# Q and K of the narrow heads whole from ScalarE, rounded and split on GpSimd, with one normalisation moved to GpSimd

### What is the reference?

```python
qkv = x @ w_qkv + b_qkv
q, k, v = jnp.split(qkv, 3, axis=-1)
sa = mha(q, k, v) @ w_so + b_so            # 16 heads of 8, scores / sqrt(8)
x = layer_norm(x + sa, ln_g, ln_b)         # "self-attention 1" and its normalisation
qc = x @ w_q + b_q
kc = y @ w_k + b_k
vc = y @ w_v + b_v
ca = mha(qc, kc, vc) @ w_co + b_co
x = layer_norm(x + ca, ln_g, ln_b)
h = jax.nn.relu(x @ w1 + b1)
h = jax.nn.relu(h @ w2 + b2)
x = layer_norm(x + h @ w3 + b3, ln_g, ln_b)
```

### Which lines change?

ScalarE writes the whole Q and K (biased, Q scaled) instead of their rounded parts. GpSimd makes the rounded part by a copy and then the rest by a subtraction. VectorE's two whole-tile operations are gone, and the PSUM bank is released by ScalarE's alone. The normalisation after self-attention 1 (NM for the first four batch entries) is done by GpSimd in four tiles at the slot of its first half; cross-attention's stays on VectorE.

```diff
-        def pool_split(pool, whole, high, low_tile, high_tile, whole_tile, done, bb):
+        def pool_split(pool, whole, high, low_tile, high_tile, whole_tile, done, bb, placed):
             pool.wait_ge(whole, bb + 1)
+            wait(pool, placed, 32 * bb)
+            nc.gpsimd.tensor_copy(high_tile.bitcast(F32R), whole_tile).then_inc(high, 1)
             pool.wait_ge(high, bb + 1)
             nc.gpsimd.tensor_tensor(low_tile.bitcast(F32R), whole_tile, high_tile, ALU.subtract).then_inc(done, 1)
...
-                pool_split(pool, q_whole, q_high, q_dense[2], q_dense[1], q_dense[0], q_low, i)
+                pool_split(pool, q_whole, q_high, q_dense[2], q_dense[1], q_dense[0], q_low, i, q_stored)
...
+            if kind == "NM" and i < B and n == 0:
+                k = 4
+                pool.wait_ge(rstd_ready, nrm(k) + i + 1)
+                for q in range(QT):
+                    last = nc.gpsimd.tensor_scalar(xn[:, i, q, :], x[:, i, q, :], mv[:, i % 2, q, 0:1], rstd[:, i % 2, q:q + 1],
+                                                   ALU.subtract, ALU.mult)
+                last.then_inc(xn_ready, 1)
...
             if kind == "QP":
-                pe.wait_ge(q_high, i + 1)
                 pe.wait_ge(q_whole, i + 1)
...
             if kind == "QE":
+                wait(act, q_low, i)
                 if i:
-                    act.wait_ge(q_stored, 32 * i)
                     act.wait_ge(misc_full, MISC_FULL["QP", i])
...
-                nc.scalar.activation(q_dense[1].bitcast(F32R), q_from(i)[:, :], ACT.Identity, bias=cols[:, c:c + 1],
-                                     scale=s1).then_inc(q_high, 1)
+                nc.scalar.activation(q_dense[0], q_from(i)[:, :], ACT.Identity, bias=cols[:, c:c + 1], scale=s1).then_inc(q_whole, 1)
...
-            if kind == "QF":
-                dve.wait_ge(q_high, i + 1)
-                wait(dve, q_low, i)
-                c = C_SQ[i // B]
-                nc.vector.tensor_scalar(q_dense[0], q_from(i)[:, :], s1, cols[:, c:c + 1], ALU.mult, ALU.add).then_inc(q_whole, 1)
...
-            if kind == "NM":
+            if kind == "NM" and i >= B:
                 dve_norm_of(dve, k, b, (0, 1) if n == 0 else (2, 3))
```

More of the change, by code:

```diff
@@ L790, in pool_narrow @@
             if kind == "QL":
-                pool_split(pool, q_whole, q_high, q_dense[2], q_dense[1], q_dense[0], q_low, i)
+                pool_split(pool, q_whole, q_high, q_dense[2], q_dense[1], q_dense[0], q_low, i, q_stored)
             if kind == "KL":
-                pool_split(pool, k_whole, k_high, k_dense[2], k_dense[1], k_dense[0], k_low, i)
+                pool_split(pool, k_whole, k_high, k_dense[2], k_dense[1], k_dense[0], k_low, i, k_stored)
             if kind == "M":
@@ L991, in misc_read @@
             if kind == "QP":
-                pe.wait_ge(q_high, i + 1)
                 pe.wait_ge(q_whole, i + 1)
             if kind == "KP":
-                pe.wait_ge(k_high, i + 1)
                 pe.wait_ge(k_whole, i + 1)
@@ L1365, in act_narrow @@
                 c = C_SQ[i // B]
-                nc.scalar.activation(q_dense[1].bitcast(F32R), q_from(i)[:, :], ACT.Identity, bias=cols[:, c:c + 1],
-                                     scale=s1).then_inc(q_high, 1)
+                nc.scalar.activation(q_dense[0], q_from(i)[:, :], ACT.Identity, bias=cols[:, c:c + 1], scale=s1).then_inc(q_whole, 1)
             if kind == "KE":
+                wait(act, k_low, i)
                 if i:
-                    act.wait_ge(k_stored, 32 * i)
                     act.wait_ge(misc_full, MISC_FULL["KP", i])
@@ L1374, in act_narrow @@
                 c = C_BK[0]
-                nc.scalar.activation(k_dense[1].bitcast(F32R), k_from(i)[:, :], ACT.Identity, bias=cols[:, c:c + 1]).then_inc(k_high, 1)
+                nc.scalar.activation(k_dense[0], k_from(i)[:, :], ACT.Identity, bias=cols[:, c:c + 1]).then_inc(k_whole, 1)
             if kind == "VE":
```

### What does the profiler show before the change?

The page is one execution under the profiler, slowest core; times in us unless marked ns, Lnnn a source line. Parts: engine busy times, 40 slices in busy tenths (PEclk is TensorE's granted clock), DMA queues, the critical chain, the costliest instruction groups (busy, mean ns, idle before and its releaser), DMA issues.

```text
span 1148.7 us, 18796 instructions
## 1 busy us (share of the span) xinstructions
PE 1075.9 (94%) x6508; PEld 678.1 (59%) x6508; DVE 772.6 (67%) x1325; ACT 677.3 (59%) x1452; POOL 480.9 (42%) x431
## 2 busy tenths in 40 slices
PE   2699999999999999999999999999999998999896
PEld 1466666666666666777666666644344333554785
DVE  4587777777777777446665753378899983765433
ACT  2477777777777777334444442327777776666230
POOL 4376677666666666224432323130120121336333
PEclk9899999999999999999999999999999999999999
DMA  4321111111211111100100000341303022220000
GB/s 131 60 52 38 38 37 38 37 38 40 49 43 38 38 37 37 47 1 1 47 1 2 1 1 1 91 126 38 92 11 83 1 51 44 57 47 1 1 10 28
DMA packets 34283, 44.04 MB, mean 38 GB/s; under 512 B 10287, under 2 KB 16751, under 8 KB 34192
## 3 DMA queue, kind: packets, MB, share of 16 engines
q1 hardware_dynamic: 33184, 39.33, 14.7%
q0 software_dynamic: 1008, 3.53, 1.0%
HBM read 18.40 MB, written 7.66 MB: 23 GB/s over the span
## 4 chain that ended last, share of the span: by engine, by line
PE 79%; DVE 7%; issue 4%; ACT 4%; SPq 2%; POOL 2%; DMA 1%; POOLq 0%; DVEq 0%; ACTq 0%
PE out_bank L916 10%; PE pt_bank L905 10%; PE score_pair L898 10%; PE score_pair L1154 6%; PE out_bank L1098 6%; PE pt_bank L1077 3%; PE score_pair L1286 3%; PE proj_bank L885 2%; PE score_pair L945 2%; PE proj_bank L935 2%; PE score_pair L1054 2%; PE out_bank L962 2%; PE proj_bank L874 2%; PE proj_bank L879 2%; PE pt_bank L952 2%
## 5 line engine op out<-in xcount | busy, mean ns | idle before, releaser
L737 POOL TENSOR_TENSOR arena<-arena,rden 128x1024 f32<-128x1024 f32 x128 | 240.7, 1894 | 167.7 <-DVE rden L1501 167.7
L1566 DVE TENSOR_REDUCE nmax<-score_pair 128x2 f32<-128x1024 f32 (+1 forms) x160 | 179.6, 1134 | 34.5 <-PE score_pair L1058 19.4
L1316 ACT ACTIVATE arena<-score_pair,nmax 128x512 f32<-128x512 f32 x256 | 175.4, 698 | 1.6 <-DVE nmax L1497 0.8
L898 PE MATMUL score_pair<-k_turn,split 128*128 128x512 f32 x512 | 161.3, 427 | 15.0 <-DMA k_turn<-split 12.9
L1497 DVE TENSOR_REDUCE nmax<-score_pair 128x2 f32<-128x1024 f32 x128 | 153.1, 1217 | 14.9 <-PE score_pair L898 13.8
L905 PEld LDWEIGHTS pt_bank<-ident,arena 128*128 128x128 f32 x1024 | 117.6, 141 | 64.7 <-issue 47.3
L1389 ACT ACTIVATE arena<-pt_bank 128x512 f32<-128x512 f32 (+1 forms) x214 | 122.3, 597 | 46.9 <-PE proj_bank L1077 17.2
L905 PE MATMUL pt_bank<-ident,arena 128*128 128x128 f32 x1024 | 146.9, 276 | 1.0 <-ACT pt_sb L1320 0.7
L1504 DVE COPY pt_sb<-pt_bank 128x512 f32<-128x512 f32 x128 | 88.5, 691 | 83.1 <-PE pt_bank L905 82.9
L916 PE MATMUL out_bank<-pt_sb,v_sb 128*64 128x512 f32 x512 | 124.0, 605 | 0.0
L898 PEld LDWEIGHTS score_pair<-k_turn,split 128*128 128x128 f32 x512 | 86.2, 193 | 28.2 <-issue 14.4
(11 more groups left out here) (236 smaller groups left out, 1965.1 us busy)
## 6 DMA issues: line engine op xcount, KB each, us to landing
k_turn<-split SPq DMA_DIRECT2D x128, 128.0 KB, 2.3
split<-rows_q SPq DMA_DIRECT2D x96, 64.0 KB
rows_q<-dense SPq DMA_DIRECT2D x16, 256.0 KB, 2.0
k_turn<-rows_k SPq DMA_DIRECT2D x48, 64.0 KB
rows_k<-dense SPq DMA_DIRECT2D x8, 256.0 KB, 2.7
x<-in_x SPq DMA_DIRECT2D x4, 256.0 KB, 3.5
wo_sb<-in_L_xattn_wo POOLq DMA_DIRECT2D x2, 512.0 KB, 5.1
arena<-in_L_xattn_w POOLq DMA_DIRECT2D x1, 1024.0 KB, 6.3
```

The source lines that it names most:

```text
L737: nc.gpsimd.tensor_tensor(pair, pair, bcast(inverse, [P, 2, S]), ALU.mult).then_inc(deep_probs, 1)
L898: last = nc.tensor.matmul(score_bank[n % 4], q_pair[h][:, a, q * P:(q + 1) * P], kk[:, a, :], start=m == 0, stop=m == 1)
L1316: nc.scalar.activation(probs_deep[:, a, n, :], score_bank[n % 4], ACT.Exp, bias=nmax[:, a, n:n + 1], accum_out=den[:, a, n:n + 1]).then_in ...
L1566: nc.vector.reduce_max(dst, src, AX.X, negate=True).then_inc(top_ready, 1)
```

### How long did it take before?

| | before |
|---|---|
| time, median of 3 runs | 1155.76 us (1155.74 to 1161.8) |
| the profiled execution: its own time, its span | 1150.51 us, 1148.7 us |
| busy over the span: PE, DVE, ACT, POOL | 94%, 67%, 59%, 42% |
| chain that ended last: PE, DVE, issue, ACT | 79%, 7%, 4%, 4% |
| VectorE's normalisation tile (L1652) from 770 to 950 us | 12 of 128x128, mean 339 ns |
| Q's whole part on VectorE (L1549) | first at 759.4, then 807.9, 858.9 us |

### What was expected?

The prediction took TensorE to bound self-attention 1, with VectorE second, and expected nothing in cross-attention or the feed-forward before. From 1155.8 us it took off 3 us, giving about 1152.8 us, between 1147 and 1158.5.

### Faster or slower?

Slower: a run takes 0.71% more time than it did.

The changed kernel takes 1166.24 us (median of 20 runs, 1155.71 to 1171.19), the kernel before 1157.1 us beside it (20 runs, 1151.0 to 1165.04). The ratio is 1.0071, with a 95% interval of 1.005 to 1.0091: slower by some 8 us. A second set of 12 runs later gave 1.0047 (1.0015 to 1.0079), some 5 us. The profiled execution is the fastest of the 20: 1155.71 us, span 1154.0 us (before 1150.51 and 1148.7).

The account below looks back on a forecast made before the run.

Parts of the forecast that it names:

- TensorE sets the pace in self-attention 1: Self-attention 1, about 752 to 960 us: TensorE is busy 29.38 to 29.54 of every 30 us, VectorE second at 26.6 to 27.4.
- the gain, 3 us from TensorE's idle time and the late maxima behind K: Self-attention 1: TensorE wins back 3 us over the three later batch elements, from recorded idle time and maxima late behind K.
- a normalisation tile on GpSimd at 0.46 us: Normalisation after self-attention 1: each of four tiles costs GpSimd an estimated 0.46 us, as a 128x128 operation, 1.8 us in all.
- The rounding copy: Split of Q and K: GpSimd's added copy before each subtraction of 1.28 us takes about 0.61 us.
- in cross-attention VectorE isn't the limit, and I expect nothing: Cross-attention, and the feed-forward before it: VectorE is not the limit there, so no change in time was expected.
- the sign: Whole kernel: 3 us faster expected; chances 0.27 for faster by over 0.5%, 0.63 for within 0.5%, 0.10 for slower.
- the strongest way to slower: Self-attention 1: a normalisation tile costs GpSimd 1.28 us, transposes of four batch elements wait over 2 us each; about 1162 us.
- these stores: Q and K of self-attention 1: stored up to a microsecond later, but wanted only tens of microseconds after.

### Why was the prediction wrong?

**Main cause.** The kernel became slower, 1166.24 against 1157.1 us (ratio 1.0071, 1.005 to 1.0091), and the part of it that every profile of the changed kernel shows is one place at the change from self- to cross-attention. There the normalisation of the last batch element, now 3.1 us on GpSimd, stands in one queue with the split of a Q (1.9 us), two residual operations (2.5 us) and the split of the row maxima. The maxima come 2.2 us late, TensorE waits 3.0 us instead of 1.2, its granted clock is 0.58 and 0.57 over the next 8 us, and what follows from the start of GpSimd's last fill of the cross-attention keys to the end, 165.1 us before, takes 170.1. With this one normalisation put back on VectorE it took 164.8 us, with the residual operations moved behind the maxima 164.8 us, and with two filler products that kept TensorE busy in the wait 167.1 us. These are profiles of single executions; what the medians show of it is under what stays open.

**Step: "TensorE sets the pace in self-attention 1".** Right, and it should have been carried through. VectorE's busy time fell by about 1 us in 30, and its waiting for score products doubled from 13.3 to 26.1 us.

**Step: the gain, 3 us from TensorE's idle time and the late maxima behind K.** Failed: self-attention 1 took 231.8 us against 231.3. TensorE's recorded idle time of 0.5 us in 30 was counted as if VectorE caused it; of the 4.7 us that TensorE stood from 770 to 950 us before, the table of waits names the operations taken off VectorE for 1.1 us and ScalarE for 1.4 us. The waits of its weight loads for row maxima hardly fell, from 4.9 to 4.6 us. And the normalisation gave back more: over those 180 us the transposes of its output waited 0.4 us before and 1.5 us after.

**Step: a normalisation tile on GpSimd at 0.46 us, by the row of a 128x128 operation, 1.8 us for four.** Mis-sized: it took 0.796 us, 3.1 us for four, where VectorE needs 0.34 us a tile. The rounding copy was right (0.61 us).
The Trainium skill, GPSIMD Engine Reference, section Engine selection, puts operations with two inputs at about half of VectorE's speed and those with one at roughly line rate; here the one with a tile and two column operands took 2.3 times VectorE's time, so taken as an operation with one input it differs from that rule, and it lies nearer to the rule for two.

**Step: "in cross-attention VectorE isn't the limit, and I expect nothing".** This is the step that cost the sign. It asked who is the limit and not who is waited for next. The last of the four normalisations falls into the steps in which cross-attention has begun, where TensorE already waited 1.2 us for GpSimd's split of the maxima. What is put ahead of that split in GpSimd's order can lengthen that wait: here the maxima came 2.2 us later, and it went from 1.2 to 3.0 us.

**Step: the strongest way to slower, transposes of four batch elements each waiting 2 us, about 1162 us.** The direction and nearly the size were right, the mechanism was not: with GpSimd at 0.8 us a tile the four transposes together waited 2.4 us, 0.9 before, and the loss came from one element, through work queued behind its normalisation.

**Left out altogether: TensorE's clock.** After the wait 8 us ran at a granted clock of 0.58 and 0.57, a mix of its two levels of 1.2 and 2.4 GHz. That is 2.8 of the 5.0 us, and the filler products, with which the maxima were as late but the clock stayed at 1.00, won 3.0 us back.
The Trainium skill, TensorE: Matmul & The Clock Gate, section What's actually happening, says that the clock follows how busy the engine has been lately; the trace agrees, as it fell behind 4 us with 0.99 us of work and, at an equally late start but with fillers in the wait, stayed at 1.00.

**What stays open.** The 5.0 us are 0.4% of the kernel. The second set of the changed kernel, 1.0047, holds little more; the first, 1.0071, leaves some 3 us that no profile accounts for. In some executions TensorE also waits 2 to 6 us at the start of self-attention 1, by inference for the transfers that place the first Q and K, with the low clock behind it. The kernel before has that wait too (3.3 us in one of its two profiles). The prediction took these stores to come up to a microsecond later at no cost; the change starts the first placement 1.6 us later, and whether that makes the wait more frequent was neither shown nor excluded. The ratios of the mended kernels (1.0021 with one normalisation back, 1.0027 with the residual moved, 1.0004 with the residual moved and the first Q and K split as before) all include 1 in their intervals. One ratio speaks against a plain sum: with only the first Q and K split as before, the profile still shows the loss at the change of attention (169.9 us), and yet the ratio is 0.9991 (0.9962 to 1.002). The fastest executions do go with the profiles, though they are the fastest of 10 to 35. The changed kernel's are 4.7 and 5.0 us above those of the kernel before beside them (1155.71 against 1151.0, 1155.16 against 1150.15). Those of the two other kernels without a remedy for the late maxima (only the normalisation moved, only the first Q and K put back) are 6.1 and 3.8 us above, and those of the four in whose profile the late maxima do not come 0.5 to 2.9 us. The filler kernel's, 6.5 us above, does not fit.

### What carries over to other kernels?

Before work is moved to an idle engine, list what stands behind it in that engine's order in every stage, the seams between stages above all, and look for a wait that this engine already ends; 42% busy over the span says nothing about that one place. Time taken off the second engine is worth what the first one waits for it, which the table of waits gives by name, and not the first one's idle time. Count a lengthened wait of TensorE with the low clock that may follow: here 2.2 us of delay brought another 2.8. And where the executions of a kernel spread by 10 us or more, as here, hold a loss of 5 us against the profiles and the fastest executions as well as the medians.

### What did the runs show of the hardware?

- Behind one wait of 3.0 us with little work ahead of it the granted clock was 0.58 and 0.57 over two stretches of 4 us in one profile of the changed kernel, 0.50 and 0.71 in the other; behind the 1.2 us of the kernel before it stayed at 1.00.
- Behind shorter waits alike in every profile the clock fell in some executions only: TensorE waits 0.69 and 0.80 us for ScalarE near the end of self-attention 1 in all eleven profiles, and the clock behind them stayed at 1.00 in nine and was 0.77, then 0.80 or 0.81, over two stretches of 4 us in two (the kernel with only the normalisation moved and the one with the fillers). The time between GpSimd's last two fills of the cross-attention keys was 54.1 us in the nine, and 55.8 and 55.2 us in the two.
- GpSimd needs 796 ns for a 128x128 operation with two column operands, more than for a copy four times as large (611 ns).
- Transfers land at times that differ by microseconds between executions of the same kernel: the two issued right behind the placement of the first Q and K landed after 4.9 us (median) in one profile of the kernel before and after 7.8 us in the other, where TensorE waited 3.3 us at the start of self-attention 1.
- VectorE's addition on 128x4 elements took 1.64 us beside GpSimd's last fill of the cross keys and 0.17 us in the median of 24, before and after alike; why was not tried.
